# A routed layer of experts: all 32 shared tiles ahead of the experts instead of half of them between them

### What does this kernel compute?

```python
g = jnp.einsum('ecd,edf->ecf', xb, w_gate)      # xb: 64 experts x 128 slots x 256
u = jnp.einsum('ecd,edf->ecf', xb, w_up)        # F = 192
h = jax.nn.silu(g) * u
y = jnp.einsum('ecf,efd->ecd', h, w_down).reshape(E * C, -1)
contrib = y[safe] * (flat_w * valid.astype(flat_w.dtype))[:, None]
routed = jax.ops.segment_sum(contrib, tok, num_segments=T)
gu = x @ ws_gate_up
sg, su = (gu[:, :SF], gu[:, SF:])
shared = jax.nn.silu(sg) * su @ ws_down
return routed + shared
```

### What does the change do?

Two lines of constants. The head now has 32 shared tiles, the groups have eight places, and every place is an expert. `kind_at` gives the kind and number of a tile from them; all engines follow it, so the shared tiles 16 to 31 move from the groups to the head, and nothing else changes.

```diff
     E, K, CAP, F, L = ROUTED, 8, 128, 192, "L1f"
     FH = F // 2
     AHEAD = 4
-    HEAD, GROUP, GROUPS = 16, 10, E // 8
-    PLACES = [0, 1, 3, 4, 5, 6, 8, 9]
+    HEAD, GROUP, GROUPS = 32, 8, E // 8
+    PLACES = list(range(8))
```

### Where does the old version spend its time?

The page is one execution under the profiler, slowest core; times in us unless marked ns, Lnnn a source line. Parts: engine busy times, 40 slices in busy tenths (PEclk is TensorE's granted clock), DMA queues, the critical chain, the costliest instruction groups (busy, mean ns, idle before and its releaser), DMA issues. The chain is left out here.

```text
span 5397.3 us, 85858 instructions
## 1 busy us (share of the span) xinstructions
PE 4114.4 (76%) x24924; PEld 2849.2 (53%) x24925; DVE 3037.0 (56%) x8759; ACT 2048.4 (38%) x4694; POOL 1224.2 (23%) x1617
## 2 busy tenths in 40 slices
PE   5777388835963999999879467779889999967606
PEld 3554255523742766666568445545556666643205
DVE  5665577732443676667633377762155556564585
ACT  3777143311211555555412124341134444432371
POOL 3443111122023123332324222321000000010151
PEclk8999688867986999999989778899999999988858
DMA  5442422131126010000039644420000000010001
GB/s 121 87 95 60 110 46 52 44 113 67 64 67 222 25 37 23 12 7 6 2 91 240 176 86 85 82 58 17 25 5 6 4 6 4 4 49 0 0 0 62
DMA packets 216380, 304.98 MB, mean 57 GB/s; under 512 B 37911, under 2 KB 173423, under 8 KB 207922
## 3 DMA queue, kind: packets, MB, share of 16 engines
q1 hardware_dynamic: 178098, 256.49, 18.3%
q0 software_dynamic: 27648, 36.18, 2.9%
q10 hardware_dynamic: 10368, 9.44, 0.5%
HBM read 190.74 MB, written 138.94 MB: 61 GB/s over the span
## 5 line engine op out<-in xcount | busy, mean ns | idle before, releaser
L1016 POOL DMA_INDIRECT x_slots<-L1fh,L1fslot_of x256 | 252.5, 986 | 78.3 <-issue 78.3
L1293 DVE TENSOR_REDUCE L3nmax<-L3score 128x1 f32<-128x512 f32 x256 | 174.2, 681 | 164.0 <-PE L3score L442 164.0
L379 ACT COPY L3pT<-L3ptp 128x512 f32<-128x512 f32 x256 | 150.0, 586 | 287.0 <-PE L3ptp L458 286.9
L1879 PE MATMUL L3fb<-L3fdownT,x 128*128 128x256 f32 x384 | 87.4, 388 | 218.0 <-DVE x L1847 217.6
L1301 ACT ACTIVATE L1prob<-L1score,L1nmax 128x256 f32<-128x256 f32 x512 | 238.7, 476 | 31.8 <-DVE L1nmax L554 18.6
L554 DVE TENSOR_REDUCE L1nmax<-L1score 128x2 f32<-128x512 f32 x256 | 174.8, 683 | 111.4 <-PE L1score L445 90.4
L2513 DVE CUSTOM_DVE_ANT_0 L0masked<-L0score,L0maskrows 128x256 f32<-128x256 f32 x512 | 192.1, 420 | 78.2 <-issue 75.3
L379 ACT COPY L1pT<-L1ptp 128x512 f32<-128x512 f32 x256 | 150.1, 586 | 204.8 <-PE L1ptp L458 195.8
L562 PE MATMUL L1work<-L1stream,L1wkv 128*128 128x256 f32 x512 | 127.3, 393 | 129.3 <-DMA L1stream<-in_ctxT 126.8
L2518 DVE TENSOR_REDUCE L2nmax<-L2score 128x2 f32<-128x512 f32 x256 | 171.8, 686 | 94.8 <-PE L2score L2706 93.9
L2628 ACT ACTIVATE L0fprobT<-L0ftscore 128x512 f32<-128x512 f32 x256 | 147.6, 603 | 170.4 <-PE L0ftscore L2723 168.8
(11 more groups left out here) (524 smaller groups left out, 11166.0 us busy)
## 6 DMA issues: line engine op xcount, KB each, us to landing
L1fwgu<-in_L1fwgu SPq DMA_DIRECT2D x64, 384.0 KB, 4.1
L0ks<-k_parts SPq DMA_DIRECT2D x96, 128.0 KB
L1fwd<-in_L1fwd SPq DMA_DIRECT2D x64, 192.0 KB, 4.3
L2ks<-k_parts SPq DMA_DIRECT2D x96, 128.0 KB
x_slots<-L1empty SPq DMA_DIRECT2D x8, 1344.0 KB, 14.8
L1fxs<-x_slots SPq DMA_DIRECT2D x64, 168.0 KB, 4.5
m_slots<-L0fnothing SPq DMA_DIRECT2D x9, 1024.0 KB, 11.2
moe0rows<-m_slots SPq DMA_DIRECT2D x72, 128.0 KB, 2.0
```

The source lines that it names most:

```text
L379: nc.scalar.copy(pT[p][:, :, :].rearrange("p a b -> p (a b)"), ptp[:, :]).then_inc(S["pT_copied"], 1)
L1016: nc.gpsimd.indirect_dma_start(dram["x_slots"], bass.IndirectOffsetOnAxis(slot_of[par][:, t, k:k + 1], 0), rows[par][:, t, :], None, bound ...
L1293: return nc.vector.tensor_reduce(nmax[:, p, 0:1], bank[:, :], AX.X, ALU.max, negate=True)
L1879: mm = nc.tensor.matmul(yp[q % 2][:, 0:D], oq[q % 2][:, k * P:(k + 1) * P], wT["down"][:, k, :], start=(k == 0), stop=(k == FT - 1))
```

### How long did it take before?

| | |
|---|---|
| median of 3 runs | 5386.8 us (5382.93 to 5397.16) |
| profiled execution | 5399.06 us, span 5397.3 us, granted clock 0.882 |
| TensorE (PE) busy over the span | 4114.4 us (76%) |
| VectorE (DVE), ScalarE (ACT), GpSimd (POOL) busy | 56%, 38%, 23% |
| indirect adds into `y_sums` from the experts | 64 issues, median 4.7 us from issue to landing |
| loads of an expert | 384 KB (gate and up), 192 KB (down), 168 KB (rows) |

### What happened to the run time?

New time over old: 1.0061, so slower.

The kernel after took 5425.89 us (median of 5 runs, 5418.05 to 5433.94), beside 5392.55 us (5382.93 to 5397.16) for the kernel before on the same chip: a ratio of 1.0061, 95% interval 1.0045 to 1.0078. The change costs 33.3 us of medians. The profiled executions have spans of 5432.0 and 5397.3 us.

A forecast was written before the change was run, and what follows sets the result against it. After the change the round trip of two y buffers was to bound the expert loop at about 226 us. Head +45 and loop -12 gave +33 us on 5386.8, about 5420 us, 8 in 10 between 5402 and 5440.

The forecast's parts named there:

- The head: Ahead of the experts: 16 shared tiles moved there at 2.82 us each add 45 us, nearly all with idle transfers.
- What the loop gives back: Loop of 64 experts: two y buffers need about 7.06 us per two experts, so 238 falls to about 226 us.
- The transfers' own time: Expert loop: transfers need 0.89 x 238 = 212 us, a limit above TensorE's 180 us; alone as limit, 5406 us.
- TensorE sets the pace before the change: Loop of 64 experts and 16 shared tiles: TensorE busy 232.4 of 238 us, transfers close behind at 0.89.
- the sum of +33: Whole kernel: head +45 us and loop -12 us give +33 us on 5386.8, about 5420 us.
- The rival: Expert loop: even stream cuts the add round trip under 5.7 us, TensorE's pace, 5387 us; within 0.3% had 0.12.

### Why the time went up as forecast, and where the sum was off

The forecast was 5420 us (5402 to 5440), slower; the kernel took 5425.89 us, 33.3 us more than the 5392.55 us of the kernel before. All 32 shared tiles now stand ahead of the experts. Below, the *head* is the time from the first load of expert weights to the first gate matmul of an expert, the *experts* are the time from there to the issue of the last add into the arrays of sums, and the *stage* is both.

**The main cause.** The experts, without shared tiles (whose inputs are on the chip already) between them, are held by their own transfers: by the load of the transfer engines, and by the time that an add takes to land and free its y buffer. TensorE could pass 64 experts in some 180 us at its 2.82 us a tile; they took 219.6 us, with the transfer engines 0.98 busy in the middle of that stretch. The head grew by 45.3 us, in which the transfer engines idle (0.01 busy in 80 us of it), and the experts' stretch fell by only 21.1 us, from 240.7: +24.2 us in the stage. The proof takes away both: with 392 KB loaded for an expert in place of 744 KB, and four y buffers in place of two, the same order of tiles took 190.0 us for the experts and 283.9 us for the stage, 3.0 us from the 280.9 us of the order before with the same small loads, where TensorE was busy in 200 of 200 us and two y buffers were enough. With the small loads and only two y buffers, 16.3 of the 24.2 us between the orders were left. With both limits away the place of the shared tiles hardly matters.

**The head: right.** 16 tiles x 2.82 us = 45 us was forecast; 45.3 us was measured.

**What the loop gives back: mis-sized, and put down to half of its cause.** The forecast had it fall by 12 us, to 226 us, because one of the two output buffers y is free again only after its add into the sums has landed, 7.06 us for two experts. It fell by 21.1 us. This trip did not grow under denser loads; three in a row were 6.48, 7.00 and 6.35 us. And the trip was not the only limit: with four y buffers alone the experts took 223.9 us, no less than 219.6. Refills of the four weight sets come back at the same rate (TensorE waited 19.9 us for rows). With eight sets and two y buffers it no longer waited for rows, and the experts still took 224.1 us. Each wait hides behind the other. Both are transfers through the same engines; that their fullness sets both is argued from the shares, and shown for the add alone (below). With small loads and two y buffers 202.4 us were left, and four y buffers brought these to 190.0 us: that much is the y trip's own.

**The transfers' own time: not a fixed amount.** The forecast took 0.89 x 238 = 212 us of transfers as a lower limit of the loop. Over the 220 us of the experts after, the share was 0.93, or 205 us, for the same bytes. The busy time of the adds, 8.08 MB each time, fell from 67 to 57 us, and that of the loads was 144 and 147 us. With eight sets and four y buffers and full loads the experts took 213.3 us, close to the 212 by luck: there the adds into one of the two arrays of sums follow each other at 6.78 us, of which the landing of one takes 5.8 us, since GpSimd issues none before the last has landed.

**TensorE sets the pace before the change: nearly.** With small loads the order before took 231.4 us instead of 240.7, so 9.3 us there were the transfers', too.

**The whole agrees better than its parts.** The stage accounts for 24.2 us, and the whole for 33.3 us, with an interval (0.45% to 0.78% of 5392.55) of 24 to 42 us. In the profiled pair 6.2 us more come ahead of the stage (it begins at 2744.2 and not at 2738.0) and 4.3 us behind it, in code that the diff leaves alone. That these 10 us belong to the change is not shown: with the same order and other loads or y buffers the stage began anywhere from 2729.1 to 2744.9 us. That the sum of +33 met the 33.3 is in part luck.

**The rival, that an even stream of adds lands faster and the loop runs at TensorE's pace (5387 us), did not happen.** An add landed in 5.0 us (median) among the experts. That is less than the 5.5 us before, so the rival had the direction right, but two scalings of one y buffer were still 6.35 to 7.00 us apart, and TensorE needs 5.64 us for two experts. What shortens it further is fewer bytes beside it: 4.2 us with small loads and four y buffers. In the run with eight sets, four y buffers and full loads it was 5.8 us beside the loads and 3.8 us once the last of them had landed. The Trainium skill ("DMA: Bandwidth & Descriptors", SWDGE vs HWDGE vs iDMA) says that transfers issued from GpSimd and from the sync engine use separate queues inside the same DMA engines, which take turns between them. By that an add beside dense loads should take longer. The 5.8 and 3.8 us of one run agree; the 5.5 us at a share of 0.89 and 5.0 us at 0.98 do not follow from it, and their order stays open.

### What carries over to other kernels?

Where work of one kind loads an engine that work of the other kind leaves idle, mixing the two hides one behind the other; setting one kind apart pays for it in full (+45.3 us) and gives back only what the slower resource allows (-21.1 us). Compare the busy time of the transfers in the mixed stretch with the time that would be left: here 0.89 x 238 = 212 us of transfers against the 193 us that remain of 238 us without 16 shared tiles. Take it as a warning and not as an exact floor, since the same transfers were busy for 205 us afterwards. The Trainium skill ("Perfetto Trace Analysis", Optimization Strategy) likewise names interleaving of regimes with different busiest engines as a possible gain; here undoing such an interleaving cost 24.2 us. And before a deeper buffer is tried against a wait, ask whether the awaited transfer runs through an engine that is full: twice the y buffers took 78 us off one wait, twice the weight and row buffers removed another of 20 us, and neither gained anything alone. Both together gained 6.3 us.

### What did the runs show of the hardware?

- An adding transfer takes more engine time for a byte than a load. From 2855 to 3035 us of the kernel after, the adds' queue moved 6.95 MB in 26.6% of the engines' time (6.95 MB / 47.9 us = 145 GB/s at full share), the loads' queue 39.92 MB in 71.5% (39.92 MB / 128.7 us = 310 GB/s). That time is not fixed by the bytes: the 8.08 MB of all adds took 57 us of the engines in the kernel after (26.0% of 219 us), 67 us before (28.2% of 238 us) and 74 us with small loads and four y buffers (39.2% of 190 us). How much of it is waiting is not shown.
- Landing depends on company: the same 128 x 256 add took a median of 4.2 us beside 392 KB of loads an expert and 5.8 us beside 744 KB with deeper buffers; in that last run it was 3.8 us after the loads had ended.
- Stages of the same code scatter between executions. In eight profiles the score matmuls of layer 2's attention, which no kernel here changes, spread from first to last over 494.2 to 503.5 us, and the experts' stage began between 2729.1 and 2744.9 us. A difference of 10 us in the whole is best read in its own stage.
